# Opening loads on other queues, a last chain by tile, and identity products in the expert search of an attention and expert kernel

**Trace summary.** The page is one execution under the profiler, slowest core; times in us unless marked ns, Lnnn a source line. Parts: engine busy times, 40 slices in busy tenths (PEclk is TensorE's granted clock), DMA queues, the critical chain, the costliest instruction groups (busy, mean ns, idle before and its releaser), DMA issues.

```text
span 804.1 us, 23354 instructions
## 1 busy us (share of the span) xinstructions
PE 748.8 (93%) x10165; PEld 383.3 (48%) x10165; DVE 625.1 (78%) x903; ACT 510.7 (64%) x979; POOL 93.2 (12%) x118
## 2 busy tenths in 40 slices
PE   7789899999999999999999999999999989458996
PEld 6544344444444544444454444444544324348995
DVE  7876998988998898989888988998898601775441
ACT  2373667778777777787677777776778895101331
POOL 2556300000001000000000000001000000302452
PEclk9898999999999999999999999999999999658998
DMA  8374506000001000000010000001000004950121
GB/s 273 94 190 131 144 6 227 13 12 22 2 22 54 22 3 22 3 23 9 15 54 22 10 15 23 2 22 55 3 2 2 2 2 155 373 204 21 33 34 20
DMA packets 33831, 47.06 MB, mean 59 GB/s; under 512 B 4072, under 2 KB 28340, under 8 KB 33316
## 3 DMA queue, kind: packets, MB, share of 16 engines
q1 hardware_dynamic: 31348, 41.60, 16.5%
q0 software_dynamic: 1536, 2.10, 1.6%
q10 hardware_dynamic: 848, 1.90, 0.7%
HBM read 33.47 MB, written 9.92 MB: 54 GB/s over the span
## 4 chain that ended last, share of the span: by engine, by line
PE 83%; DVE 6%; ACT 3%; issue 2%; DMA 2%; SPq 2%; POOL 1%; DVEq 0%; POOLq 0%; ACTq 0%
PE psum L1066 43%; PE psum L1160 22%; PE psum L1263 4%; PE psum L1273 3%; PE psum L1112 3%; ACT p_ring L908 2%; DVE k_st L1350 1%; PE psum L1223 1%; DMA kparts<-p_ring 1%; PE psum L1099 1%; DVE mx L1378 1%; PE psum L1105 1%; SPq L536 1%; PE psum L1008 1%; PE psum L991 1%
## 5 line engine op out<-in xcount | busy, mean ns | idle before, releaser
L908 ACT ACTIVATE p_ring<-psum 128x512 f32<-128x512 f32 x832 | 441.5, 602 | 145.4 <-PE psum L1066 143.2
L1378 DVE TENSOR_REDUCE mx<-psum 128x1 f32<-128x802 f32 (+1 forms) x512 | 485.9, 986 | 51.3 <-PE psum L1066 36.6
L1066 PE MATMUL psum<-q_st,k_st 101*32 101x512 bf16 x3328 | 276.4, 381 | 6.0 <-ACT p_ring L908 5.3
L1066 PE MATMUL psum<-k_st,q_st 99*32 99x401 bf16 (+1 forms) x3808 | 246.3, 335 | 0.3
L1160 PE MATMUL psum<-p_ring,v_sb 128*32 128x512 f32 x1664 | 216.4, 593 | 0.0
L1066 PEld LDWEIGHTS psum<-k_st,q_st 99*32 99x32 bf16 x3808 | 93.9, 96 | 144.5 <-DVE mx L1378 53.9
L1066 PEld LDWEIGHTS psum<-q_st,k_st 101*32 101x32 bf16 x3328 | 88.0, 96 | 146.6 <-ACT p_ring L908 101.9
L742 POOL TENSOR_TENSOR ve<-mv,eps_sb 128x2 f32<-128x2 f32 (+1 forms) x10 | 1.9, 193 | 586.3 <-DVE mv L1427 586.2
L954 ACT ACTIVATE hT<-psum,b_sb 128x128 f32<-128x128 f32 x64 | 17.4, 382 | 81.5 <-PE psum L1263 81.5
L1160 PEld LDWEIGHTS psum<-p_ring,v_sb 128*32 128x32 f32 x1664 | 49.8, 110 | 26.4 <-ACT pv_sb L891 3.3
L1401 DVE RECIPROCAL rden<-psum 128x16 f32<-128x16 f32 x16 | 4.1, 257 | 39.6 <-PE psum L1099 39.6
(11 more groups left out here) (151 smaller groups left out, 526.1 us busy)
## 6 DMA issues: line engine op xcount, KB each, us to landing
k_st<-in_w SPq DMA_DIRECT2D x6, 1024.0 KB, 11.5
q_st<-qparts SPq DMA_DIRECT2D x84, 64.0 KB, 2.3
wslot<-in_w SPq DMA_DIRECT2D x4, 1024.0 KB, 9.8
k_st<-kparts SPq DMA_DIRECT2D x18, 208.0 KB, 4.6
qparts<-p_ring SPq DMA_DIRECT2D x6, 384.0 KB, 4.8
x_res<-in_x SPq DMA_DIRECT2D x4, 512.0 KB, 8.9
out_x<-x_res SPq DMA_DIRECT2D x4, 512.0 KB, 3.0
xn_rows<-xn SPq DMA_DIRECT2D x4, 512.0 KB, 3.5
```

Source lines behind the costliest of these rows:

```text
L908: act.activation(p_ring[:, p_place(g, s), hh, :], st[:, ST_PLACE[n], :], ACT.Exp).then_inc(exp_done, 1)
L1066: ins = pe.matmul(place[lo:lo + HSLOT, :], weights[:, lo:lo + HSLOT], moving, start=True, stop=True)
L1378: dve.tensor_reduce(mx[:, t * HG + hh, half:half + 1], w[:, :, 0:HALF[half][1]], AX.XY, ALU.max) \
```

**Old kernel.**

| what | us |
|---|---|
| median of 3 runs | 807.24 |
| profiled execution, its own time | 805.86 |
| its span in the trace | 804.1 |
| busy: TensorE / VectorE / ScalarE / GpSimd | 748.8 / 625.1 / 510.7 / 93.2 |
| last product with V ends | 675.48 |
| search begins / ends | 692.38 / 718.43 |
| first gather's transfer begins, lasts | 727.21, 4.43 |
| transfer of the last but one scatter begins, lasts | 793.99, 3.78 |

**Task.**

```python
x = x + xcond(layernorm(x), ctx, ctx, tau, delta)
    # q, k, v = linear(...); scores = (q k^T * tau + delta[key]) / sqrt(16)
    # softmax over the 1601 keys, times v, then a linear layer
x = x + ffn(layernorm(x))
    # logits = x Wg^T (8 experts); Sm = softmax over experts
    # each expert takes its 128 tokens of highest Sm (top_k along the 2048 tokens)
    # out = G * (gelu(x[I] W1 + b1) W2 + b2), added back to rows I
```

**Modification.** Five things are done. The ones rows of `k_st` are no longer filled by VectorE but come with delta, as two more rows of `dparts`, on GpSimd's queue; the first block of x and the first group's queries are loaded from ScalarE's queue, and SyncE's stores and loads stand in another order. The tiles of V are spread otherwise over the opening, and two of the four early maxima of the second group move into the first slot. The last chain is written out by tile with PSUM places of its own, ScalarE keeps the turned tiles, and GpSimd only takes the power. Identity products stand ahead of the search and in its rounds, and 20 instead of 12 behind the first list. VectorE marks the second expert's tokens only when the first gather has been asked for, the bias of an expert is multiplied with its gate beforehand, and the last expert's up-projection is in two halves around the product before.

```diff
-OPEN_EARLY = 4
-OPEN_STEPS = [3, 3, 3, 3, 3, 3, 3, 3, 4]
+OPEN_EARLY = 2
+OPEN_STEPS = [3, 3, 3, 3, 3, 4, 3, 4, 4]
...
-WARM_UP = 25
+WARM_UP, WARM_FETCH = 17, 12
+WARM_SEARCH, WARM_ROUND = 5, 5
+WARM_TILE = [3, 2, 1, 0, 0]
...
             first_k(0, 0, part_hi)
-            sp.wait_ge(d_chain, 5)
-            sp.dma_start(dparts.rearrange("j (t k) -> t j k", k=P), dl_parts[:, :, :]).then_inc(d_stored, 16)
             first_k(1, 0, part_hi)
-            sp.wait_ge(d_stored, 16)
-            sp.wait_ge(ones_rows, 1)
-            load_delta(slice(0, HG), k_delta)
             first_k(0, 1, part_mid)
...
-            for part, made in enumerate((part_hi, part_mid, part_lo)):
-                near_q(0, part, made, 3, q_first)
             store_job(0)
+            store_job(1)
             for part, made in enumerate((part_hi, part_mid, part_lo)):
                 near_q(1, part, made, 3, q_loaded[1])
-            store_job(1)
-            load_delta(slice(HG, H), k_delta_rest)
             await_job(0)
             await_job(1)
+            store_job(3)
             load_k(1)
-            store_job(3)
...
             rstd_of(0)
             delta()
-            for i in range(1, NB):
-                rstd_of(i)
+            rstd_of(1)
+            pool.wait_ge(d_chain, 5)
+            pool.wait_ge(ones_rows, 1)
+            pool.dma_start(dparts.rearrange("j (t k) -> t j k", k=P), dl_parts[:, :, :]).then_inc(d_stored, 16)
+            rstd_of(2)
+            pool.wait_ge(d_stored, 16)
+            load_delta(slice(0, HG), k_delta)
+            rstd_of(3)
+            pool.wait_ge(q_first, 16 * NPROD)
+            load_delta(slice(HG, H), k_delta_rest)
...
+            act.dma_start(x_res[:, 0:TB, :], x[0:QB, :].rearrange("(t p) d -> p t d", p=P)).then_inc(in_x[0], 16)
...
+            def near_q(part, made):
+                act.wait_ge(made, 3)
+                for j, (_, of_q) in enumerate(PRODUCTS):
+                    if of_q == part:
+                        act.dma_start(q_st[product_rows(j), 0, :, :], parts[2][0:GR, part, 0:QB]).then_inc(q_first, 16)
...
+                if (what, i) == (hi, 2):
+                    near_q(0, part_hi)
+                elif (what, i) == (mid, 2):
+                    near_q(1, part_mid)
+                    near_q(2, part_lo)
...
-            for i in range(TB):
-                normalise2(NB - 1, i)
+            for t in range(TB):
+                keep_turned(t, turn_made, turn_kept, turn_ps)
+            act.wait_ge(xn_free, 16 * NB)
+            normalise_last(0)
+            for t in range(TB):
+                if t + 1 < TB:
+                    normalise_last(t + 1)
+                keep_turned(t, xt_made, xt_kept, xt_ps)
...
+            turn_tile(0, attn, turn_ps, turn_made, turn_kept)
+            for t in range(TB):
+                if t + 1 < TB:
+                    turn_tile(t + 1, attn, turn_ps, turn_made, turn_kept)
+                project_tile(t)
...
+            pe.wait_ge(route_read, TB)
+            warm_up(WARM_SEARCH, st[:, 0, :])
             with pe.Fori(0, BITS // DIGIT) as i:
...
                 ins.then_inc(sums_ready, 1)
+                warm_up(WARM_ROUND, st[:, 0, :])
...
-            warm_up(WARM_UP // 2)
+            warm_up(WARM_FETCH)
             make_list(0)
-            warm_up(WARM_UP // 2)
+            warm_up(20)
             turn_tokens(0)
...
+                elif e + 1 == E - 1:
+                    up(e + 1, 0, NF // 2)
+                    down(e)
+                    up(e + 1, NF // 2, NF)
+                    continue
...
-            two_ones = float(np.array([0x3F803F80], np.uint32).view(np.float32)[0])
-            dve.memset(k_st[R_DELTA:P, :, :].rearrange("p h k -> p (h k)").bitcast(F32), two_ones).then_inc(ones_rows, 1)
+            dve.memset(dl_parts[:, NPART:NPART + NJ, :], 1.0).then_inc(ones_rows, 1)
...
+            for t in range(TB):
+                add_tile(t)
+                if t:
+                    moments_tile(t - 1)
+                statistics_tile(t)
+                if t:
+                    shift_tile(t - 1)
+            moments_tile(TB - 1)
+            shift_tile(TB - 1)
...
-                dve.tensor_tensor(y_sb[e % 2], y_ps[e % 2], b2_bc[:, e, :], ALU.add).then_inc(y_chain, 1)
-                dve.wait_ge(y_chain, e + 1)
-                dve.tensor_scalar(y_sb[e % 2], y_sb[e % 2], gate[:, e:e + 1], None, ALU.mult).then_inc(y_done, 1)
+                dve.scalar_tensor_tensor(out=y_sb[e % 2], in0=y_ps[e % 2], scalar=gate[:, e:e + 1], in1=b2_bc[:, e, :],
+                                         op0=ALU.mult, op1=ALU.add).then_inc(y_done, 1)
...
             listed(0)
+            dve.wait_ge(first_asked, 1)
             mark(1)
```

More of the change, by code:

```diff
@@ L95 @@
 PRO_PARITY = PRO_USES % 2
-USE_V_LAST, USE_ROW, USE_V_LATE, USE_OPEN = (P1_USES + i for i in range(4))
-A_USES = PRO_USES + USE_OPEN + OPEN_EARLY
+USE_V_LAST, USE_ROW, USE_OPEN, USE_V_LATE, USE_OPEN_REST = (P1_USES + i for i in range(5))
+A_USES = PRO_USES + USE_OPEN_REST + OPEN_EARLY - 1
 assert V_USES == V_NEAR + 2
@@ L244, in build @@
         qparts = nc.dram_tensor("qparts", (G, NPART, GR, S), BF16).ap()
-        dparts = nc.dram_tensor("dparts", (NPART, SKP), BF16).ap()
+        dparts = nc.dram_tensor("dparts", (NPART + NJ, SKP), BF16).ap()
         xn_rows = nc.dram_tensor("xn_rows", (S, D), F32).ap()
@@ L269, in build @@
         dl = sb("dl", [KT, P])
-        dl_parts = sb("dl_parts", [KT, NPART, P], BF16)
+        dl_parts = sb("dl_parts", [KT, NPART + NJ, P], BF16)
         stats = sb("stats", [P, TB, 6])
@@ L358, in build @@
         y_ps = [st[:, 2, 0:D], pv[:, 0:D]]
+        turn_ps = [psum[:, i, 0:D].rearrange("p (c q) -> p c q", c=NC) for i in (1, 2)]
+        proj_ps = [psum[:, i, 0:D] for i in (3, 7)]
+        xt_ps = [psum[:, i, 0:D].rearrange("p (c q) -> p c q", c=NC) for i in (5, 6)]
+        aT_ps = psum[:, 0, :]
+        route_ps = [psum[:, i, 0:E] for i in (0, 1, 2, 3)]
         in_x = [sem(f"in_x{i}") for i in range(NB)]
@@ L365, in build @@
         in_wv = sem("in_wv")
+        in_bv = sem("in_bv")
         in_wq = sem("in_wq")
@@ L448, in build @@
         y_ready = sem("y_ready")
-        y_chain = sem("y_chain")
+        turn_made, turn_kept = sem("turn_made"), sem("turn_kept")
+        proj_made, proj_added = sem("proj_made"), sem("proj_added")
+        xt_made, xt_kept = sem("xt_made"), sem("xt_kept")
+        route_made, route_read = sem("route_made"), sem("route_read")
+        aT_made, aT_read = sem("aT_made"), sem("aT_read")
+        shift_ready = sem("shift_ready")
+        h_half, h_half_done = sem("h_half"), sem("h_half_done")
+        first_asked = sem("first_asked")
         y_done = sem("y_done")
@@ L478, in load_x @@
             def load_x(i):
+                assert i
                 sp.dma_start(x_res[:, TB * i:TB * i + TB, :],
@@ L491, in _ @@
             sp.dma_start(wq_sb, wqT.rearrange("(c p) o -> p c o", p=P)).then_inc(in_wq, 16)
+            sp.dma_start(wv_sb, wvT.rearrange("(c p) o -> p c o", p=P)).then_inc(in_wv, 16)
             load_x(1)
-            sp.dma_start(wv_sb, wvT.rearrange("(c p) o -> p c o", p=P)).then_inc(in_wv, 16)
-            sp.dma_start(bv_bc[:, :], bv.partition_broadcast(P)).then_inc(in_wv, 16)
+            sp.dma_start(bv_bc[:, :], bv.partition_broadcast(P)).then_inc(in_bv, 16)
             load_x(2)
@@ L613, in _ @@
             store_job(8)
+            load_k(2)
+            load_q(0, 2)
             load_k(3)
@@ L706, in _, with load_delta @@
                 pool.wait_ge(q_ones_set, half + 1)
+            def load_delta(heads, signal):
+                n = heads.stop - heads.start
+                pool.dma_start(k_st[R_DELTA:R_ALL, heads, :], dparts.unsqueeze(1).broadcast_to([NPART + NJ, n, SKP])) \
+                    .then_inc(signal, 16)
             rstd_of(0)
             delta()
-            for i in range(1, NB):
-                rstd_of(i)
+            rstd_of(1)
[8 more added lines that the diff above has]
+            load_delta(slice(HG, H), k_delta_rest)
             for j in range(NEAR_JOBS, len(JOBS)):
@@ L745, in norm2, with norm_last @@
                 pool.tensor_tensor(nmr[:, t], nmr[:, t], minus_one[:, t], ALU.mult).then_inc(ln2_ready, 1)
+            def norm_last(k):
+                pool.wait_ge(mv2_ready, piece_count(NB - 1, k))
+                pool.tensor_tensor(rstd[:, k:k + 1], ve[:, k:k + 1], half_pow[:, k:k + 1], ALU.pow).then_inc(ln2_ready, 1)
             with pool.Fori(0, NB - 1) as b:
@@ L749, in _ @@
                     norm2(b, k)
-            for k in range(pieces_of(NB - 1)):
-                norm2(NB - 1, k)
+            for k in range(TB):
+                norm_last(k)
             pool.wait_ge(prob_ready, NB)
@@ L778, in gather @@
                     .then_inc(gathered[e], 16)
+                if e == 0:
+                    pool.sem_inc(first_asked, 1)
             for e in range(3):
@@ L944, in _, with keep_turned, normalise_last @@
```

(164 more changed lines are left out.)

13 lines of the change are left out of this document (1 added, 12 removed).

**Effect.** The kernel now needs 1.4% less time.

The changed kernel takes 795.37 us (median of 4 runs, 794.27 to 796.34) against 807.14 us for the kernel before (4 runs): ratio 0.9864, 95% interval 0.9847 to 0.9881, so 11.8 us less. The profiled execution took 796.34 us, its span is 794.6 us, 9.5 us shorter than the span before.

The account below looks back on a forecast made before the run. TensorE, busy 93% of the span, was taken as the bound, so only its waits in the opening and behind the last attention product could move the end; terms summed to -17.6 us, 789.6, said as 790 us, range 784 to 797.

Parts of the forecast that it names:

- Opening: Before the first exponentials: no ones fill, x and first queries loaded sooner; counted as 7 us less.
- the first maxima would come some 8 us earlier: In the opening: without the fill and with queries on ScalarE's queue, the first maxima start some 8 us earlier.
- a possible last arrival: In the opening: delta's new path through GpSimd may arrive last, so 7 us was counted.
- The two maxima moved into the first slot: Behind the opening: two maxima moved there are paid back in the first slot, counted as 0.
- Last chain: From 675.48 to 692.13 us: by tile, ScalarE copying and only the power on GpSimd, -3.5 us.
- the overlap of normalisation with the projection: In the last chain: working by tile lets normalisation overlap projection, part of the -3.5 us.
- Search and ranks: Search rounds and ranks: identity products fit VectorE's gap and raise TensorE's clock, -1.5 us with the ranks.
- First gather: First expert's tokens: the gather's issue no longer runs beside the next marking, about -1.3 us.
- First up-projection: After the first gather: with products up to its landing it runs at 3.57 instead of 6.18 us, -2.6 us.
- Tail: Last experts: half an up-projection, 1.8 us, leaves the path ahead of the last but one scatter, -1.7 us.
- The way to the other side: Low clock, products outlast gaps in search and behind first list (about +6 us), delta 7 us late: 811 us; slower 0.03.

**Why the prediction came out as it did.**

The forecast was 790 us, 784 to 797, from a sum of -17.6 us; measured were -11.8 us. The direction and most mechanisms held, and the terms for the opening, the last chain, the first gather and the first up-projection were too large.

**Main cause of the gain.** The opening and the tail each bring a part. With the new opening alone the kernel took 802.32 us against 806.49 us, 4.2 us less; the traces of the whole change put the end of the last product with V at 671.48 instead of 675.48 us. The new tail brings the rest, 128.62 to 123.12 us in the traces: the last chain 2.1 us, the search and the ranks 1.8, the way to the end of the first up-projection 0.6, the tail 1.0. No run had the new tail alone, and none separates the fill that is gone from the loads on other queues.

**Opening: forecast 7 us, got 4.** The step that failed is that the first maxima would come some 8 us earlier; they came 2.5 us earlier (37.68 to 35.14). The first part of the chain did what was forecast: without the 11.15 us fill the queries were turned 7.3 us earlier, and the first queries had landed at 30.99 us. But the delta and ones rows, moved to GpSimd, were asked for only at 31.27 us, behind a power that waited 3.88 us for statistics. Their store to DRAM had itself stood behind the power before that one: it was asked for at 24.63 us and took 3.9 us to land. The prediction named this path as a possible last arrival and took 1 us off for it; TensorE waited 4.15. With the store and the load of delta moved ahead of those powers the maxima started at 31.39 us, the end of the last product with V came 4.23 us earlier, and the kernel took 791.59 us (ratio 0.9816 against 0.9864). Even then the maxima, which now waited for the queries, started 6.3 and not 8 us earlier than before.

The two maxima moved into the first slot were put at nothing, and the new places of the early maxima (those of the second group) came out better. Between the first maxima and the first score tile the lead grew by 3.5 us: before, the early maxima kept the score tile from 81.06 us, when V's products ended, to 84.80 us; after, only from 78.50 to 78.76 us. The first slots gave 2.0 us back (a lead of 6.04 us at the first score tile, 4.00 us at the end of the attention). So 1.5 of the 4 us are luck: the forecast had nothing for them.

**Last chain: forecast 3.5 us, got 2.1** (19.05 to 16.96 us from the last product with V to the first round's sums; 16.65 to 14.56 to the probabilities). The step that failed is the overlap of normalisation with the projection, booked as a gain. In the kernel before, it was already there: the first tile's normalisation began at 683.79 us, and the projection ended at 684.29. After the change these are 678.53 and 678.82 us. The timelines, before and then after:

```profile
682.32 1.97 PE L1112 MATMUL psum<-wo_sb,turned 128*128 128x256 f32 x8 [0.39 <-DVE x_res L1411]
...
683.79 0.60 ACT L917 ACTIVATE xn<-x_res,nmr,rstd 128x256 f32<-128x256 f32 x1 [7.65 <-POOL nmr L745]
```

```profile
676.93 1.89 PE L1294 MATMUL psum<-wo_sb,turned 128*128 128x256 f32 x8
...
678.53 0.60 ACT L989 ACTIVATE xn<-x_res,nmr,rstd 128x256 f32<-128x256 f32 x1 [1.02 <-DVE nmr L1658]
```

What got shorter is the projection, which ended 7.3 instead of 8.8 us after the last product with V, and the way from there to the probabilities, 7.2 instead of 7.8 us. In the latter TensorE worked without a gap from 680.55 to 684.62 us, at full clock (0.99 from 679.90 to 685.10 us). The identity products in it, 0.87 us, are not the loss: without them the chain took 17.59 us, at a clock of 0.81 in the same stretch. No run tried the parts of the new chain one by one, so what each of them gave stays open.

**Search and ranks: forecast 1.5 us, got 1.8.** The mechanism is as forecast. With the products TensorE was busy 8.40 us of 10 and granted full clock, without them 4.12 us and half clock, and the nine rounds and the ranks together then took 1.8 us more. A round gained only 0.1 us, as VectorE paces it. The Trainium skill, "TensorE: Matmul & The Clock Gate", Part 1, says that the clock is gated by how busy TensorE has lately been; these two stretches agree.

**First gather: forecast -1.3 us, got +0.5** (4.43 to 4.97 us of transfer). That the marking beside it slows the gather was right; the step that failed is that the new wait keeps them apart. The wait ends when GpSimd has asked, not when it has finished, so the marking still began 0.11 us ahead of GpSimd's work. In both kernels GpSimd finished 1.0 to 1.1 us after the marking ended (728.79 and 729.90 us before, 721.37 and 722.37 us after). The wait only put the marking some 0.6 us later after the list than before, and the end of GpSimd's part some 0.5 us later with it. With the marking held until the tokens had landed, GpSimd's part took 1.13 us and the transfer 2.95 us. That won next to nothing, as the marking then stood in the way of the first up-projection and took 1.9 us back of the 2.0 by which the tokens landed earlier. The Trainium skill, "SBUF — State Buffer", section "Who interferes with whom", says that the port pair shared by VectorE and GpSimd is an exclusive lock, that a VectorE instruction with two inputs in SBUF contends with a GpSimd instruction that reads SBUF, and that the order of issue decides who blocks. The trace agrees for the gather: the second one, which began 0.02 us ahead of its marking, took 0.95 us. It doesn't show a marking that is held: beside that gather it took 2.30 us, alone 2.29.

**First up-projection: forecast -2.6 us, got -0.7** (6.18 to 5.47 us; 1.0 with the turned tokens ahead of it). The step that failed is that it would run at full clock to its end: it began at full clock, but from 726 to 728 us the granted clock was 0.50. The products up to the landing were not in place either: the 20 end at 722.38 us, the tokens land at 724.16. With 28 it took 3.84 us. But an execution with 20 products and the same gap, in a kernel without products between the tiles of the last chain, took 3.84 us as well. So it is not shown that the gap is the cause, and what decides stays open.

**Tail: forecast -1.7 us, got -1.3** to the start of the last scatter, of which the end gave 0.35 back. The half up-projection is 1.78 us, as forecast. But once the scatter before comes earlier, the last one no longer waits for it: it begins at 788.67 us, 0.27 us after the last product has been weighted (788.40). This is read from the traces; no run had the halves alone.

**The way to the other side.** One half of it came: GpSimd's delta was late. The other didn't: in the search the granted clock was 1.00 from 700 to 710 us, and the products ended in their gaps. Its price of 811 us doesn't follow from the terms named with it, as 807.24 + 6 + 7 - 3.5 is 816.7; it comes out at 811 only if the gains of the gather, the first up-projection and the tail, 5.6 us, are taken off too.

**What to carry to other kernels.**

A load moved to another engine's queue inherits that engine's program order: look at what stands in front of it and what that waits for, as here two powers that nobody needed yet put the first maxima 3.75 us later. A wait that should keep two engines apart has to end when the first one has finished, not when it has begun; and it pays only if what is held back doesn't then stand on the path itself, as the marking did here. Before an overlap is priced, look in the timeline of before whether it is already there. When a slow producer is sped up, price the next arrival of the same join from the rows before booking the gain.

**What the runs showed of the hardware that was not expected.**

The same instructions ran at two clocks in executions of kernels that share this code. The 16 products for V ahead of slot 0 took 5.42 us in the profile of the whole change and 3.73 us with the new opening alone. TensorE was busy the same 3.68 us of these 4. The stretch of the whole change first, then that of the opening alone:

```profile
72.00:76.00 4.00, 3.68 (x15) 2.64 (x15) 1.69 (x3) 1.06 (x1) 2.83 (x2) 0.75 0.23 53
```

```profile
72.00:76.00 4.00, 3.68 (x19) 2.85 (x20) 1.75 (x3) 1.06 (x1) 2.83 (x2) 1.00 0.20 48
```

Of the seven traces with the new opening five had 3.73 us, two 5.42. These 1.7 us lie on the path (78.76 against 77.13 us for the first score tile, with the first maxima at 35.14 and 35.19), so a single trace can miss a stage by that much. This may be a part of why the medians differ by 11.8 us and the spans by 9.5. The Trainium skill, "TensorE: Matmul & The Clock Gate", Part 1, says that the warm-up to the full clock is run-variable, so that one kernel shows different numbers of slow products at its start. These stretches show such a difference in the middle of a kernel, 0.75 against 1.00.
